# Gated product split before it is turned by DMA, and the base's linear part made one stage ahead

### What is the reference?

```python
def derivative(q, p, drive):
    dq = q - q ** 3 / 3.0 - p + drive + jnp.tanh(q) @ coupling.T + bias
    dp = EPSILON * (q + ALPHA - BETA * p)
    return dq, dp
# each step: k1 at (q, p); k2 and k3 at half a step; k4 at a whole step, DT = 0.01
q_next = clip(q + DT / 6 * (dq1 + 2 * dq2 + 2 * dq3 + dq4)); p_next likewise
# 64 steps, drive = x[:, t]; q of every step is a row of xf: 64 * 64 rows of 512
y, g = split(xf @ shared_gw.T)                       # 704 hidden columns each
shared = (silu(g) * y) @ shared_dw.T
scores = sigmoid(xf @ gate_w.T); top 2 of (scores + gate_bias), weights normed
for e in range(8):                                   # 352 hidden columns each
    g_e, u_e = split(xf @ up_w[e].T)
    out += (silu(g_e) * u_e) @ down_w[e].T * we[:, None]
return x + shared + out
```

### What does the change do?

The gated product is no longer turned by TensorE, except in the 21 jobs of the tail. VectorE writes the product into PSUM, ScalarE and VectorE split it into f16 halves, both right behind tanh's low half of an odd stage, and one DMA transpose on SyncE's queue turns both halves into `ht`, which the down product now waits for. The base's part without the cubic, `given`, is made by VectorE one stage ahead, behind tanh's low half and ahead of the halves. The next base is then `given` less the cubic, in place of two operations behind the cubic, and the fourth stage's own sum (old line 754) goes into the cubic's constant.

```diff
--- before.py
+++ after.py
@@ -28,6 +28,7 @@
 STEP = [DT / 2, DT / 2, DT, DT / 6]
+OWN = [1.0, 0.0, 0.0, 1.0 / 3.0]
 
@@ -135,6 +136,8 @@
 JOB_OF += [JOBS0[TILES + 1] + x for x in range(SLOTS - XFIRST)]
+TURNED = JOBS0[TILES + 1]
+assert TURNED % 2 == 0
 
...
@@ -190,18 +193,21 @@
         base = sb("base", [P, NC, B])
+        given = sb("given", [P, NC, B])
         vel = sb("vel", [P, NC, B])
         ref = sb("ref", [P, NC, B])
         th = sb("th", [P, 2, NC, B], F16)
         drv = [sb(f"drv{i}", [P, NC, B]) for i in range(STEPS)]
 
         qp = sb("qp", [P, 2, NC, P], F16)
-        hid = sb("hid", [P, H])
+        halves = [sb(f"halves{i}", [P, 2, len(HK) * P], F16) for i in range(2)]
+        gate_out = [half[:].rearrange("p a h -> p (a h)")[:, 0:2 * H].bitcast(F32) for half in halves]
+        hid = gate_out[0]
         ht = sb("ht", [P, 2, len(HK), P], F16)
         io = sb("io", [P, 2, GM, IOW])
         res = sb("res", [P, N])
         x_t = [late[i].rearrange("p (c t) -> p c t", t=P) for i in range(2)]
-        y = [late[2].bitcast(F32), sb("y1", [P, N])]
+        y = [late[2 + i].bitcast(F32) for i in range(2)]
         ident = sb("ident", [P, P])
...
@@ -233,6 +240,8 @@
         ps_n = pb("ps_n", [P, 512])
+        padded = ps_t[:].rearrange("p k t -> p (k t)")
+        prod = padded[:, 0:H]
         tanh_bank = pb("tanh", [P, 2, NC, B])
...
@@ -347,7 +356,7 @@
                 t = pos.tiles(STEPS, 0, st + STEPS)
-                sp.wait_ge(s["qsum"], pos.tiles(3 * STEPS, 0, 3 * st + 2))
+                sp.wait_ge(s["qsum"], pos.tiles(2 * STEPS, 0, 2 * st + 2))
                 sp.dma_start(drv[st][:], drive[t]).then_inc(s[f"drv_in{st}"], 16)
...
@@ -396,6 +405,15 @@
 
+            def halves_turned(pos, j):
+
+                n = pos.jobs(j)
+                sp.wait_ge(s["hts_rdy"], n + 1)
+                if n:
+                    sp.wait_ge(s["y_mm"], n)
+                sp.dma_start_transpose(ht[:].rearrange("p a k t -> p (a k) t"),
+                                       halves[n % 2][:].rearrange("p a h -> p (a h)")).then_inc(s["ht_in"], 16)
+
             def residual_in(pos):
@@ -407,6 +425,8 @@
             def tile_part(pos, chain, ffn, experts, last=False):
+                if pos.tile > XTILE:
+                    halves_turned(pos, -1)
                 if ffn:
@@ -426,6 +446,10 @@
                         residual_in(pos)
+                    if ffn and i in (2, 4):
+                        halves_turned(pos, i // 2 - 1)
+                    if experts and i == 6:
+                        halves_turned(pos, 2)
                     if chain and i == 3:
@@ -450,6 +474,7 @@
 
+            halves_turned(tail_pos(0), -1)
             sp.wait_ge(s["todo_rdy"], len(GROUPS))
@@ -517,7 +542,7 @@
                     pool.wait_ge(s["psum1"], t + 1)
-                    pool.wait_ge(s["base_rdy"], g + 1)
+                    pool.wait_ge(s["given_rdy"], g + 1)
                 if k == 3:
@@ -527,7 +552,7 @@
 
-                    pool.wait_ge(s["half_base"], g + 1)
+                    pool.wait_ge(s["given_rdy"], g + 1)
                     pool.wait_ge(s["ref_rdy"], t + 1)
...
@@ -615,7 +640,8 @@
                     act.wait_ge(s["q_rdy"], g + 1)
-                act.activation(cube, src[:], ACT.Square, scale=3.0 ** -0.5).then_inc(s["sq_rdy"], 1)
+                act.activation(cube, src[:], ACT.Square,
+                               scale=(STEP[i % STAGES] / 3.0) ** 0.5).then_inc(s["sq_rdy"], 1)
 
@@ -645,11 +671,21 @@
 
-                act.wait_ge(s["up_mm"], pos.jobs(j) + 1)
-                act.activation(hid[:], ps_g[:, 0:H], ACT.Silu, scale=1.0 / (SW * SX)).then_inc(s["sg_rdy"], 1)
+                n = pos.jobs(j)
+                act.wait_ge(s["up_mm"], n + 1)
+                if pos.tile > TILES:
+                    act.wait_ge(s["ht_in"], 16 * (TURNED - 1))
+                elif n >= 2:
+                    act.wait_ge(s["ht_in"], 16 * (n - 1))
+                act.activation(hid if pos.tile > TILES else gate_out[n % 2], ps_g[:, 0:H], ACT.Silu, scale=1.0 / (SW * SX)).then_inc(s["sg_rdy"], 1)
 
             def hidden_lead(pos, j):
-                act.wait_ge(s["ht_mm"], pos.jobs(j) + 1)
+                n = pos.jobs(j)
+                act.wait_ge(s["h_rdy"], n + 1)
+                act.activation(halves[n % 2][:, 0], padded, ACT.Copy).then_inc(s["hth_rdy"], 1)
+
+            def turned_lead(pos, j):
+                act.wait_ge(s["ht_mm"], pos.jobs(j) - TURNED + 1)
                 act.activation(ht[:, 0], ps_t[:], ACT.Copy).then_inc(s["hth_rdy"], 1)
@@ -675,15 +711,8 @@
                         velocity(pos, i)
-
-                    if before and i == 0:
-                        hidden_lead(pos, -1)
                     if ffn and not experts and i in (1, 3):
                         gate_of(pos, i // 2)
-                    if ffn and i in (2, 4):
-                        hidden_lead(pos, i // 2 - 1)
-                    if experts and i == 6:
-                        hidden_lead(pos, 2)
                     if chain and i % STAGES == 0:
@@ -705,6 +734,8 @@
                                            scale=SX).then_inc(s["qh_rdy"], 1)
+                    if ffn and i in (1, 3) or experts and i in (5, 7):
+                        hidden_lead(pos, i // 2)
                     if pos.tile in FIRST_OF[1:] and i == 0:
...
@@ -749,31 +778,18 @@
                 g, t = pos.tiles(GS, 0, i), pos.tiles(STEPS, 0, st)
-                if k == 3:
-                    dve.wait_ge(s["qsum"], 3 * t + 2)
-                    stt(q[1][:], q[3][:], 1.0 / 3.0, q[1][:], ALU.mult, ALU.add).then_inc(s["qsum"], 1)
-
                 dve.wait_ge(s["sq_rdy"], g + 1)
-                stt(cube, cube, 1.0, q[k][:], ALU.subtract, ALU.mult).then_inc(s["cubic_rdy"], 1)
+                stt(cube, cube, STEP[k] + OWN[k], q[k][:], ALU.subtract, ALU.mult).then_inc(s["cubic_rdy"], 1)
                 if i == 0 and ffn:
                     end_of_tile(pos)
                 if route_of(pos.tile):
                     g_route, table = route_of(pos.tile)
                     routing(g_route, table[i][0])
-                if k < 2:
-                    dve.wait_ge(s["ref_rdy"], t + 1)
-                elif k == 2:
-                    dve.wait_ge(s["ref2_rdy"], t + 1)
-                else:
-                    dve.wait_ge(s["qsum"], 3 * t + 3)
-                dve.wait_ge(s["cubic_rdy"], g + 1)
-                stt(cube, cube, -STEP[k], (q[1] if k == 3 else ref)[:], ALU.mult,
-                    ALU.add).then_inc(s["half_base"], 1)
                 if route_of(pos.tile):
                     routing(g_route, table[i][1])
-                p_ready(dve, pos, i)
-                dve.wait_ge(s["half_base"], g + 1)
-                stt(base[:], p[k][:], -STEP[k] / BETA, cube, ALU.mult, ALU.add).then_inc(s["base_rdy"], 1)
+                dve.wait_ge(s["cubic_rdy"], g + 1)
+                dve.wait_ge(s["given_rdy"], g + 1)
+                tt(base[:], given[:], cube, ALU.subtract).then_inc(s["base_rdy"], 1)
                 if k == 2:
...
@@ -813,6 +829,22 @@
                                       ALU.min).then_inc(s["p0_rdy"], 1)
+
+            def given_of(pos, i):
+
+                k, st = i % STAGES, i // STAGES
+                t = pos.tiles(STEPS, 0, st)
+                p_ready(dve, pos, i)
+                if k == 0:
+                    dve.wait_ge(s["d_rdy"], t + 1)
+                    rest = drv[st]
+                elif k == 3:
+                    dve.wait_ge(s["qsum"], 2 * t + 2)
+                    rest = q[1]
+                else:
+                    dve.wait_ge(s["ref_rdy" if k == 1 else "ref2_rdy"], t + 1)
+                    rest = ref
+                stt(given[:], p[k][:], -STEP[k] / BETA, rest[:], ALU.mult, ALU.add).then_inc(s["given_rdy"], 1)
 
@@ -956,9 +988,16 @@
                 dve.wait_ge(s["sg_rdy"], pos.jobs(j) + 1)
-                stt(hid[:], ps_u[:, 0:H], SH / (SW * SX), hid[:], ALU.mult, ALU.mult).then_inc(s["h_rdy"], 1)
+                last = pos.tile > TILES
+                stt(hid if last else prod, ps_u[:, 0:H], SH / (SW * SX), hid if last else gate_out[pos.jobs(j) % 2],
+                    ALU.mult, ALU.mult).then_inc(s["h_rdy"], 1)
 
             def hidden_rest(pos, j):
+                n = pos.jobs(j)
+                dve.wait_ge(s["hth_rdy"], n + 1)
+                tt(halves[n % 2][:, 1], padded, halves[n % 2][:, 0], ALU.subtract).then_inc(s["hts_rdy"], 1)
+
+            def turned_rest(pos, j):
                 dve.wait_ge(s["hth_rdy"], pos.jobs(j) + 1)
@@ -998,14 +1037,14 @@
                             piece_lo(dve, n)
-                    if before and i == 0:
-                        hidden_rest(pos, -1)
-                    if ffn and i in (2, 4):
-                        hidden_rest(pos, i // 2 - 1)
-                    if experts and i == 6:
-                        hidden_rest(pos, 2)
                     if chain:
                         tanh_rest(pos, i)
```

(45 more changed lines are left out.)

### What did one profiled run look like?

The page is one execution under the profiler, slowest core; times in us unless marked ns, Lnnn a source line. Parts: engine busy times, 40 slices in busy tenths (PEclk is TensorE's granted clock), DMA queues, the critical chain, the costliest instruction groups (busy, mean ns, idle before and its releaser), DMA issues.

```text
span 1361.6 us, 46031 instructions
## 1 busy us (share of the span) xinstructions
PE 1218.5 (89%) x17664; PEld 881.6 (65%) x17664; DVE 1062.1 (78%) x2952; ACT 696.4 (51%) x1915; POOL 835.5 (61%) x1003
## 2 busy tenths in 40 slices
PE   3767667777999999999999999999999999999996
PEld 3555545555777677767777777777777777765664
DVE  6888898888888888888888888888888888851111
ACT  5666656565555555545555545555555554522222
POOL 5777767576665757566766666665666665742222
PEclk9898889898999999999999999999999999999999
DMA  7323324122333424343434344333433333466664
GB/s 254 130 76 114 107 101 125 46 48 64 57 84 65 90 49 91 59 95 63 85 64 95 64 80 80 72 74 59 95 57 84 58 89 64 88 147 107 92 94 62
DMA packets 170870, 116.67 MB, mean 86 GB/s; under 512 B 134752, under 2 KB 143072, under 8 KB 169376
## 3 DMA queue, kind: packets, MB, share of 16 engines
q1 hardware_dynamic: 154672, 75.90, 24.9%
q0 software_dynamic: 15984, 37.83, 14.4%
HBM read 39.95 MB, written 46.74 MB: 64 GB/s over the span
## 4 chain that ended last, share of the span: by engine, by line
PE 54%; DVE 25%; POOL 8%; ACT 6%; issue 6%; DMA 1%; SPq 0%; POOLq 0%; DVEq 0%; ACTq 0%
PE ps_g L1077 13%; PE ps_u L1077 13%; PE ps_y L1091 10%; PE ps_rk L1058 5%; PE ps_rk L1053 5%; PE ps_rk L1054 5%; DVE th L820 3%; DVE tanh L770 2%; POOL expert_rows L543 2%; DVE q L795 2%; DVE tanh L757 2%; ACT th L615 2%; DVE arena L319 2%; DVE base L776 2%; PE ps_t L1084 2%
## 5 line engine op out<-in xcount | busy, mean ns | idle before, releaser
L1053 PE MATMUL ps_rk<-th,cw 128*128 128x64 f16 x4096 | 286.6, 196 | 93.2 <-ACT th L615 81.2
L1053 PEld LDWEIGHTS ps_rk<-th,cw 128*128 128x128 f16 x4096 | 266.5, 100 | 113.3 <-ACT th L615 91.8
L1091 PE MATMUL ps_y<-arena,ht 128*128 (+3 forms) x1215 | 289.8, 384 | 1.7 <-DVE ht L963 1.6
L1054 PE MATMUL ps_rk<-th,cw 128*128 128x64 f16 x4096 | 286.3, 196 | 0.0
L527 POOL TENSOR_TENSOR p<-p,vel 128x256 f32<-128x256 f32 x192 | 143.3, 746 | 216.7 <-ACT vel L623 131.6
L1054 PEld LDWEIGHTS ps_rk<-th,cw 128*128 128x128 f16 x4096 | 261.3, 100 | 6.4
L1077 PE MATMUL ps_g<-arena 128*128 x852 | 256.4, 314 | 3.3 <-DMA arena<-expert_rows 3.3
L516 POOL TENSOR_TENSOR vel<-q,p 128x256 f32<-128x256 f32 x256 | 221.7, 866 | 59.8 <-DVE q L795 39.0
L1077 PE MATMUL ps_u<-arena 128*128 x852 | 256.4, 314 | 0.0
L1077 PE MATMUL ps_g<-arena,qp 128*128 128x352 f16 x768 | 231.5, 314 | 0.0
L1077 PE MATMUL ps_u<-arena,qp 128*128 128x352 f16 x768 | 231.3, 314 | 0.0
(11 more groups left out here) (138 smaller groups left out, 2338.7 us busy)
## 6 DMA issues: line engine op xcount, KB each, us to landing
arena<-in_up SPq DMA_DIRECT2D x10, 1408.0 KB, 7.6
result<-res SPq DMA_DIRECT2D x33, 256.0 KB, 2.0
drv<-in_drive SPq DMA_DIRECT2D x64, 128.0 KB, 2.3
res<-in_rows SPq DMA_DIRECT2D x32, 256.0 KB, 3.7
arena<-in_down SPq DMA_DIRECT2D x20, 256.0 KB, 5.3
arena<-in_down SPq DMA_DIRECT2D x10, 192.0 KB, 6.4
arena<-expert_rows SPq DMA_TRANSPOSE x71, 4.7
tok<-expert_rows SPq DMA_DIRECT2D x71, 0.5 KB, 2.3
```

The lines of the kernel that those rows point to most:

```text
L1053: mm(ps_rk[:, o], lo, th[:, 0, k], start=o == k == 0, stop=False)
L1054: mm(ps_rk[:, o], hi, th[:, 0, k], start=False, stop=False)
L1091: last = mm(ps_y[:], ht[0:hn, a, k], weights(hn, b, UP + k * N, N), start=first and k == 0 and a == b, stop=final and k == len(HK) - 1 and ...
```

### How long did it take before?

| | |
|---|---|
| time, median of 3 | 1366.2 us (1365.16 to 1370.81) |
| the profiled execution | 1363.36 us, span 1361.6 us |
| TensorE matmuls (PE) | 1218.5 us busy, 89% |
| VectorE (DVE) | 1062.1 us, 78% |
| GpSimd (POOL) | 835.5 us, 61% |
| ScalarE (ACT) | 696.4 us, 51% |
| chain that ended last | PE 54%, DVE 25%, POOL 8%, ACT 6%, issue 6%, DMA 1% |

### Faster or slower?

The edit cost 2.6% of the run time.

The changed kernel took 1401.8 us (median of 4 runs, 1398.72 to 1404.98) against 1365.76 us before (also 4 runs): 1.026 times as long, 95% interval 1.0231 to 1.0288. The forecast was 1326 us, faster.

A forecast was written before the change was run, and what follows sets the result against it. TensorE was taken to bound the kernel from about 300 us, the chain of states before. About 50 us of gain (44 from turns, 6 from VectorE), less 8 and 2 us: 1366 - 50 + 10 = 1326 us, between 1298 and 1362.

The forecast's parts named there:

- TensorE bounds the full stretch, so its time is the kernel's.: From about 300 us until the chain of states ends, TensorE, busy 195.5 of 200 us, bounds the kernel.
- 8 us were set aside for VectorE's new order: In odd stages, VectorE's product and halves turn some of the win into waits: 8 us off the gain.
- One turn is worth 0.44 us, 100 of them 44 us.: Each turn taken off TensorE wins 0.44 us; a hundred lie after about 300 us: 44 us.
- The transposes land in time.: Turned halves land in 3.1 us, with about 4.5 us before the down product; 2 us off for early weight loads.
- The forecast's strongest counter-case: New transposes land in 5.3 us, 114 down products wait 0.8 us each: 91 us, about 1407 us; slower overall had 0.10.
- The early stretch gives 6 us.: In the first 300 us, where the chain sets the pace, fewer VectorE operations and dependent steps give 6 us.
- The shorter base gives a little, early.: Two dependent steps behind the cubic become one, part of the 6 us put on VectorE's savings in the first 300 us.

### Why was the prediction wrong?

**The main cause is the order of VectorE's list at the seam between tiles.** In stage 0 of each tile the router (the product that scores the experts) and the first up product need `qp`, the low half of the last state; in every second tile the router also needs `todo`, the list of jobs, made right behind it. The change put two operations of VectorE in front of both: the linear part of stage 0's base, `given` (0.76 us), and the halves of the last job (0.47 us). TensorE, which arrives about 0.3 us earlier with its turn gone, then waits: before, the router mostly started 0.46 us behind the start of the coupling's last 16 matmuls, and what it takes beyond that went from 4.2 to 42.2 us over 31 seams, and stage 0 from 5.32 to 7.09 us. Moving just those two operations behind the low half took the kernel from 1401.8 to 1367.5 us. One operation of 1.37 us whose result nothing uses, put in that place of the kernel before, made it 51.9 us slower. The larger share is the base's part: moved alone it gave 27.4 us. It is also longer there than it has to be: it took 0.83 us at the seam, beside an operation of GpSimd, and 0.42 us wherever none was in progress (last section).

The forecast argued as follows.

- *TensorE bounds the full stretch, so its time is the kernel's.* Right as a reading (195.5 of 200 us busy), but it holds only while nothing else comes later. The low half was ready 0.49 us, and every second time the list of jobs only 0.27 us, before TensorE used it in the kernel before. I looked at the slack of one stage, stage 1, and took it for all eight. This is the step that failed: 8 us were set aside for VectorE's new order, in odd stages, where the seam cost 38 us.
- *One turn is worth 0.44 us, 100 of them 44 us.* Mis-sized. Where TensorE stays the limit, in stages 1 and 7, a turn gives 0.33 us: its three instructions overlap with what stands beside them, so the distance between two starts in the weight loads' row is not the time that removing them gives. In stage 5 it gave 0.14 us and in stage 3 nothing (that stage grew by 0.18 us), since these stages end when the next state comes (at the end of stage 3 TensorE waited for tanh's high half already before the change, 7.2 us in 11 of 21 tiles).
- *The transposes land in time.* Right for the main loop: 2.8 us each, and TensorE waited for them 1.0 us from 400 to 1180 us. Wrong for the last tile, where no stages of the chain lie between halves and down product: the stretch from the chain's last stage to the end grew from 170.3 to 179.8 us. TensorE waited 5.6 us for the transposes there, and with the seam mended, turning the last tile's four jobs by TensorE again shortened the stretch by 8.2 us. The forecast's strongest counter-case, late landings worth 91 us, gave 1407 us, near the measured time, for a reason that the runs do not show: that nearness is luck.
- *The early stretch gives 6 us.* It lost: the first eight tiles took 318.4 us against 312.1. Of this 2.9 us is the seam. Either part of the change alone costs about as much: 316.9 us with the base's part alone, of which 2.8 us again is the seam, and 316.9 us with the turning by DMA alone, where the router starts as early as before. From 10 to 325 us TensorE no longer waits for the gated product ahead of the turns (14.6 us before), but it waits for tanh's high half 88.9 us instead of 72.7: here the chain of states sets the pace, and a turn less on TensorE gives nothing. What makes the rest of the loss was not isolated.
- *The shorter base gives a little, early.* The sign was right and the place was not: it gave 0.4 us in each tile of the full stretch and nothing early. Alone it made the kernel 0.37% faster (1361.5 us, interval 0.19 to 0.55%). With the turning by DMA alone, without it, the kernel took 1454.9 us: product and halves then stand in front of a base of two or three operations, the next state comes up to 2.6 us behind the coupling, and TensorE waited 53.9 us for its high half from 400 to 1260 us.

In sum, by the profiled spans (1361.6 to 1399.0 us): the seams cost 38.0 us, the end 9.5, the early tiles besides their seams 3.4, which is 50.9 us of loss against a rise of 37.4; so the turns and the shorter base gave about 13.5 us (the difference, which also holds 4.4 us of idle time ahead of stage 1 that no cause in the profile explains), where I had summed 50. With the seam mended and the last tile turned by TensorE, the kernel took 1360.1 us, no better beyond the noise than the base's part alone (1361.5 us): beyond the seam, turning by DMA is worth nothing measurable here. The next state begins 1.6 to 1.9 us behind the coupling's end in stages 0, 2, 3, 4 and 6 even with the seam mended (before 0.6 to 1.3). By these rows VectorE used up the slack that the turns left; no run separates the operations that did it.

The Trainium skill, in "Perfetto Trace Analysis", section "Optimization Strategies", says that where the matmul engine idles waiting for others, those on the critical path are what to optimise. The traces agree in the narrower sense that it is a place in VectorE's list that counts here (the router's wait for `qp` and `todo`: 28.8 us in 21 tiles), and not its load, which fell from 1062.1 to 1054.3 us.

### What carries over to other kernels?

When work moves inside an in-order engine's list, look at every consumer behind the new place, at each phase of the loop and above all at its seam, and compare the added time with that consumer's slack; a mean busy share of 86% says nothing of it. Put what another engine waits for first, and work with a later reader behind it. Price a removed instruction by the change in the period, not by its distance in the timeline, and when a transfer replaces an engine's work, check the last iteration, where nothing is left to cover it. Where an added VectorE operation reads both its inputs from SBUF, look at what GpSimd does at that moment.

### What did the runs show of the hardware?

The linear part of the base, `given`, took between 0.41 and 1.74 us in the changed kernel, always with the same shape. In tiles 10 to 29 it is about 0.83 us in stages 0 and 4 and 0.42 us in stages 1 and 7, and it varies in the others. Its instructions (min, median, max in ns):

```profile
L847 DVE SCALAR_TENSOR_TENSOR given<-p,ref x128: 409/417/1741, 15.9 to 1214.4; 128x256 f32<-128x256 f32 x128
L847 DVE SCALAR_TENSOR_TENSOR given<-p,drv x64: 411/833/840, 11.6 to 1206.1; 128x256 f32<-128x256 f32 x64
L847 DVE SCALAR_TENSOR_TENSOR given<-p,q x64: 414/417/1543, 23.2 to 1218.9; 128x256 f32<-128x256 f32 x64
```

In stages 0 and 4 the operation and GpSimd's `vel` are released by the same result, the clipped `p`. At the seam shown above GpSimd's ran in the changed kernel as follows (first line); two stages later `given` ran with no operation of GpSimd beside it (second line):

```profile
775.62 0.73 POOL L541 TENSOR_TENSOR vel<-q,p 128x256 f32<-128x256 f32 x1 [0.23 <-DVE p L830]
...
786.46 0.41 DVE L847 SCALAR_TENSOR_TENSOR given<-p,ref 128x256 f32<-128x256 f32 x1
```

The first ended at 776.35, 0.27 us before `given` did, which had been in line since 775.79. The whole run says the same. All 64 operations of `given` that started with no operation of GpSimd in progress took 0.41 to 0.42 us. Of the 124 that started while `vel` was in progress, nine in ten ended 0.28 to 0.31 us after `vel` had ended.

The kernel before has the counterpart. There the base's two operations read only one input from SBUF, the other from PSUM (`tanh` in the rows), and they took the same time beside GpSimd as without it. At the same seam, and over the whole run:

```profile
760.76 0.73 POOL L527 TENSOR_TENSOR p<-p,vel 128x256 f32<-128x256 f32 x1 [0.69 <-ACT vel L623]
...
761.00 0.42 DVE L776 SCALAR_TENSOR_TENSOR base<-p,tanh 128x256 f32<-128x256 f32 x1
```

```profile
L776 DVE SCALAR_TENSOR_TENSOR base<-p,tanh x256: 406/422/423, 12.9 to 1191.5; 128x256 f32<-128x256 f32 x128
```

Of these 256, 68 started while an operation of GpSimd was in progress, and none took more than 0.423 us. So the change moved the linear part from an operation that GpSimd does not hold up to one that it does. The Trainium skill, "SBUF — State Buffer", section "SBUF: two separate sides", says that a VectorE operation with two SBUF inputs and a GpSimd operation share a port pair by an exclusive lock and that the later one blocks for the whole of the other. The 0.83 us beside 0.42, the ends right behind `vel` and the operations with one SBUF input agree with this. No run here took GpSimd's operation away or put an input of `given` into PSUM, so what this would give back at the seam is not measured.
